# Loads of the residual input in the last stage: four buffers and an early issue in place of two buffers and a late one

**Profiler page.** The page is one execution under the profiler, slowest core; times in us unless marked ns, Lnnn a source line. Parts: engine busy times, 40 slices in busy tenths (PEclk is TensorE's granted clock), DMA queues, the critical chain, the costliest instruction groups (busy, mean ns, idle before and its releaser), DMA issues.

```text
span 2848.9 us, 28428 instructions; the slowest of 8 cores (2833.9 to 2848.9 us)
## 1 busy us (share of the span) xinstructions
PE 2621.3 (92%) x11877; PEld 1200.2 (42%) x12118; DVE 259.5 (9%) x408; ACT 381.0 (13%) x565; POOL 189.1 (7%) x358
## 2 busy tenths in 40 slices
PE   3898999999959999999987999999996999999994
PEld 1444444444424444444433444444443444444441
DVE  3124000000023200000012400000001200000001
ACT  0312110101201210101021201010102111010110
POOL 0000000000000000000000000000000000000000
PEclk9999999999979999999998999999998999999997
DMA  8278999999866798888865778888875698888982
GB/s 149 52 123 131 152 152 153 153 153 152 128 134 120 131 152 153 154 150 153 155 131 123 146 137 154 151 154 153 154 135 120 124 157 154 153 151 153 154 152 67
DMA packets 64784, 400.47 MB, mean 141 GB/s; under 512 B 7041, under 2 KB 7313, under 8 KB 19602
## 3 DMA queue, kind: packets, MB, share of 16 engines
q0 software_dynamic: 52768, 373.32, 76.6%
q1 hardware_dynamic: 11890, 25.31, 3.4%
HBM read 763.51 MB, written 8.39 MB: 271 GB/s over the span
## 4 chain that ended last, share of the span: by engine, by line
PE 87%; DMA 7%; DVE 3%; issue 1%; ACT 1%; SPq 0%; DVEq 0%; ACTq 0%; POOL 0%; POOLq 0%
PE pb L514 62%; PE pb L541 8%; PE pb L446 7%; PE pb L423 6%; DMA xt_r<-xT 5%; PE pb L476 2%; DMA g_sb<-iwT 1%; PE pb L374 1%; DVE s_sb L575 1%; PE pb L400 1%; DVE h_sb L460 1%; ACT t L554 0%; DVE s_sb L561 0%; PE pb L284 0%; SPq L579 0%
## 5 line engine op out<-in xcount | busy, mean ns | idle before, releaser
L514 PE MATMUL pb<-g_sb,wring 128*128 128x512 bf16 x4016 | 880.5, 379 | 4.2
L514 PE MATMUL pb<-h_sb,wring 128*128 128x512 bf16 x4013 | 880.0, 379 | 4.4
L514 PEld LDWEIGHTS pb<-g_sb,wring 128*128 128x128 bf16 x4096 | 400.8, 98 | 483.3
L514 PEld LDWEIGHTS pb<-h_sb,wring 128*128 128x128 bf16 x4096 | 400.6, 98 | 482.7
L446 PE MATMUL pb<-xn_fm,wring 128*128 128x512 bf16 x1002 | 235.9, 386 | 80.7 <-DVE h_sb L460 79.4
L541 PE MATMUL pb<-h_sb,wring 128*128 128x512 bf16 x1001 | 229.1, 389 | 20.4 <-ACT t L554 19.1
L423 PE MATMUL pb<-xn_fm,wring 128*128 128x512 bf16 x1006 | 230.2, 379 | 0.9
L561 DVE TENSOR_TENSOR s_sb<-t,s_sb 128x512 f32<-128x512 bf16 x32 | 22.2, 692 | 2021.4 <-ACT t L554 2018.9
L525 ACT ACTIVATE h_sb<-pb,h2s_c 128x512 bf16<-128x512 f32 x128 | 87.9, 687 | 795.8 <-PE pb L514 786.9
L446 PEld LDWEIGHTS pb<-xn_fm,wring 128*128 128x128 bf16 x1024 | 101.4, 99 | 205.6 <-issue 89.0
L525 ACT ACTIVATE g_sb<-pb,h1s_c 128x512 bf16<-128x512 f32 x128 | 88.0, 687 | 692.9 <-PE pb L514 683.9
(11 more groups left out here) (67 smaller groups left out, 418.3 us busy)
## 6 DMA issues: line engine op xcount, KB each, us to landing
wring<-h1p POOLq DMA_DIRECT2D x128, 1024.0 KB, 9.4
wring<-h2p POOLq DMA_DIRECT2D x128, 1024.0 KB, 9.3
wring<-w1p POOLq DMA_DIRECT2D x32, 1024.0 KB, 9.8
wring<-w2p POOLq DMA_DIRECT2D x32, 1024.0 KB, 11.1
wring<-w3p POOLq DMA_DIRECT2D x32, 1024.0 KB, 8.8
x_ln<-x SPq DMA_DIRECT2D x16, 512.0 KB, 5.7
xt_r<-xT SPq DMA_DIRECT2D x32, 256.0 KB, 4.4
y<-s_sb SPq DMA_DIRECT2D x32, 256.0 KB, 3.1
```

Of the source, the lines that this page charges most:

```text
L514: ii = t.matmul(p[quad[og]][:, :], wring[:, slot, k8, og * 128:(og + 1) * 128], src_sb[:, kk * 8 + k8, :], start=(kk == 0 and k8 == 0), st ...
```

**Old kernel.**

| what | value |
|---|---|
| measured time, median of 3 runs | 2850.02 us |
| the profiled execution: its own time | 2850.51 us |
| the profiled execution: span of the slowest core (core 2) | 2848.9 us |
| spans of the 8 cores | 2833.9 to 2848.9 us |
| mean granted TensorE clock of core 2 | 0.971 of full speed |
| TensorE matmul busy | 2621.3 us, 92% of the span |
| VectorE busy | 259.5 us, 9% |
| ScalarE busy | 381.0 us, 13% |
| bytes moved by the core's DMA | 400.47 MB, mean 141 GB/s |
| chain that ended last, by engine | PE 87%, DMA 7%, DVE 3%, issue 1%, ACT 1% |
| of that, DMA xt_r<-xT | 5% of the span |

**Computes.**

```python
xn = layernorm(x)                                   # x: (4, 4096, 1024)
# attention part, all widths 1024
def rfs(xw):
    dot = einsum('...d,rd->...r', xw, xis[:, None] * proj_matrix)
    corr = (0.5 * sum(xw * xw, -1))[..., None] * xis * xis
    return 1 / sqrt(1024) * exp(xis) * exp(dot - corr)
s = einsum('bsr,or->bso', rfs(xn), rfs(input_weights))
# ffn part, 1024 -> 4096 -> 4096 -> 4096 -> 1024, each tlin is (x @ w.T) * scale
h = silu(tlin(xn, w1)) * tlin(xn, w2)
h = gelu(tlin(h, h1)); h = gelu(tlin(h, h2))
g = silu(tlin(h, w3))
return x + s * g
```

**Patch.**

`xt_r` gets four slots in place of two, each with its own semaphore. The loads of tiles 0 to 3 are issued ahead of the loop over the adds, without regard to the sweep's progress except for the slot's last reader; the load of tile dc+4 is issued behind the store of tile dc. Apart from that, the row of xis goes to its place in `projT_sb` by one casting DMA from GpSimd's queue, in place of a load by SyncE and a copy on VectorE; the matmuls wait for it.

```diff
-        xt_r = sb("xt_r", [128, 2, 512], F32)
+        xt_r = sb("xt_r", [128, 4, 512], F32)
...
-        xis_row = sb("xis_row", [1, R], F32)
...
-        d_xt = [Ctr(nc, stack, f"d_xt{i}", sy) for i in range(2)]
+        d_xt = [Ctr(nc, stack, f"d_xt{i}", sy) for i in range(4)]
...
-        sy.dma_start(xis_row[0:1, :], xis[None, :]).then_inc(d_misc.sem, 16)
-        d_misc.n += 16
-
-        V(lambda: v.memset(projT_sb[:, 8, :], 0.0))
+
+        ms_p8 = V(lambda: v.memset(projT_sb[:, 8, :], 0.0))
...
-        need(v, d_misc, d_misc.n)
-        V(lambda: v.tensor_copy(projT_sb[0:1, 8, :], xis_row[0:1, :]))
+        cast_sem["xisrow"] = Ctr(nc, stack, "cs_xisrow", g)
+        g.wait_ge(cV.sem, ms_p8)
+        g.dma_start(projT_sb[0:1, 8, :], xis[None, :]).then_inc(cast_sem["xisrow"].sem, 16)
+        cast_sem["xisrow"].n = 16
...
             need(t, cast_sem["projT"], 16)
+            need(t, cast_sem["xisrow"], 16)
...
-            for dc in range(8):
-                slot = dc % 2
+            def xt_load(dc):
+                slot = dc % 4
                 need(sy, cV, xt_guard.get(slot, 0))
                 sy.dma_start(xt_r[:, slot, :],
                              xT[dc * 128:(dc + 1) * 128, tok0:tok0 + TS])\
                     .then_inc(d_xt[slot].sem, 16)
                 d_xt[slot].n += 16
+
+            for dc in range(4):
+                xt_load(dc)
+            for dc in range(8):
+                slot = dc % 4
                 need(v, cV, sg_done[dc])
-                need(v, d_xt[slot], d_xt[slot].n)
+                need(v, d_xt[slot], d_xt[slot].n if dc >= 4 else 16 * (d_xt[slot].n // 16))
                 av = V(lambda dc=dc, slot=slot: v.tensor_add(
                     s_sb[:, dc, :], xt_r[:, slot, :], s_sb[:, dc, :]))
                 xt_guard[slot] = av
...
                 d_y[dc].n += 16
                 y_val[dc] = d_y[dc].n
+                if dc + 4 < 8:
+                    xt_load(dc + 4)
```

**After the run.** The edit saved 3.7% of the run time.

The changed kernel takes 2744.85 us against 2851.93 us for the kernel before in the same comparison (medians of all executions). In some executions of either kernel one die is granted a lower clock and the time is much longer, and every other time and ratio here leaves them out: the medians are then 2744.8 and 2848.5 us, and the ratio of the two sets is 0.963, 95% interval 0.9619 to 0.9641. The profiled execution took 2744.85 us, the span of its slowest core (core 7) is 2743.2 us, the spans of the eight cores 2735.9 to 2743.2 us.

A forecast was written before the change was run, and what follows sets the result against it. TensorE bounds the kernel, except where a sweep's final adds hold VectorE. Terms 79.4 + 5 + 24 = 108 us off 2850 give 2742 us; the forecast was 2744 us, 8 times in 10 between 2732 and 2770.

The forecast's parts named there:

- The stops: At the three sweep boundaries, TensorE waiting for banks that VectorE frees in L460 behind the adds: 79.4 us, all to go.
- The slow matmuls behind a stop: The 16 matmuls behind each boundary stop, 5.39 us against 3.62, about 1.8 us each time: about 5 us to go.
- The fear that TensorE without its stops would be granted a lower clock: Over TensorE's 2621 us, mean clock falls from 0.971 to 0.95, costing about 57 us and giving 2799 us.
- The loads at a boundary: Four late loads together take 10 to 12 us, so adds end near 783 us, before L460 is wanted at about 786.
- The margin of TensorE: At boundaries, adds with loads beside weight loads could run until about 790 us, leaving stops of some 4 us each, 2754 us.
- The end: Behind the last sweep, late loads land near 2818.5 to 2820, so the end is about 2825 instead of 2848.9: 24 us saved.
- The start: The xis row moves to the queue behind iwT but is needed only after eight squares and the sums: 0 gained.

**Why the prediction was right.**

**The main cause.** The kernel before issued its eight loads of xT one at a time at the end of each sweep, each behind the store of the tile before, and VectorE sat in its adds for seven such turns, 49 to 61 us at a boundary. Behind them in VectorE's program stand the instructions that free TensorE's banks for the next sweep, and TensorE stopped. With the loads issued ahead these stops, 79.4 us on the slowest core, are 0, and the three sweeps that hold them are 83.5 us shorter, four fifths of the gain of 105.7. Another 18.4 us is the same chain where nothing lies behind it, at the end of the kernel; the last 3.8 us are at the start and in sweep 0. With four buffers but the old order of issue the kernel took 2844.9 us against 2844.8 before, ratio 1.0004; with two buffers and early issue 2746.8, ratio 0.966. So it is the order of issue, not the buffers. With the loads changed and the xis row loaded as before it took 2742.2 us, ratio 0.9639, the whole gain.

**The stops, predicted at 79.4 us.** Right in size and cause. The Trainium skill (PSUM — Partial Sum Buffer, Engine vs sequencer instructions) says that the queues of ScalarE, VectorE and GpSimd are strictly first in, first out; the trace agrees, since L460 started 0.1 us behind the last of the adds (828.15 + 0.69 to 828.96) though its matmuls had been done for over 40 us. The spread of the cores in the profile before says the same: core 1, with 67.9 us of stops, had a span of 2833.9 us, core 4 with 76.7 us one of 2845.3, core 2 with 79.4 us one of 2848.9. After, where no core stops there, the spread is 7.3 us in place of 15.

**The slow matmuls behind a stop, predicted at 5 us.** About right: the three sweeps gained 83.5 - 79.4 = 4.1 us beyond the stops. The first 16 matmuls behind the three stops took 5.2, 5.5 and 5.8 us until the next group started, where 16 at full clock take 3.45, so these groups alone cost 6.1 us; 1.7 us came back in another place, as told below. In the kernel before, the first stop and the 6 us behind it look like this (stretch, its length, busy time and count of PE, PEld, DVE, ACT and POOL, then granted clock, DMA share, GB/s):

```profile
796.00:830.00 34.00, 0.58 (x3) 0.09 (x1) 3.70 (x6) 0.14 (x1) 0.00 (x0) 0.56 0.58 110
830.00:836.00 6.00, 5.28 (x17) 2.05 (x18) 2.08 (x3) 1.23 (x2) 0.00 (x0) 0.64 1.02 337
836.00:845.00 9.00, 8.95 (x42) 4.04 (x42) 3.02 (x5) 1.37 (x2) 1.06 (x2) 1.00 0.71 120
```

While TensorE stands still the granted clock goes to the lower of its two levels, 0.5 of full speed (1.2 of 2.4 GHz): it is 0.50 from 802 us until 834, 3 us after TensorE works again, and from 835.5 us it is 1.00. The mean over the span rose from 0.971 to 0.988. The fear that TensorE without its stops would be granted a lower clock, which would have cost 57 us, didn't come true as a whole: the low clock came with the stops. But a small piece of it is there. On cores 6 and 7 of the changed kernel the clock dips at two of the three boundaries though TensorE doesn't stop, and the feature matmuls take 16.57 us in place of 15.70, 0.87 us more each time:

```profile
770.00:775.00 5.00, 5.00 (x21) 2.12 (x20) 1.39 (x2) 1.91 (x3) 0.00 (x0) 0.85 0.93 322
```

The other six cores don't show it, and neither does any core of the kernel with the loads changed alone. Its cause stays open.

**The loads at a boundary, predicted to let the adds end near 783 us, 15 us after the first.** They ended 13.3 us after it (764.16 to 777.41). All 32 loads of xT, now issued in groups of four, took a median of 7.5 us from issue to landing where one at a time had taken 4.4, but four of them pass in that time.

**The margin of TensorE was underrated.** The prediction counted a stop from the moment that L460 is wanted, about 786 us, and so 4 us each for adds that end at 790. This step was wrong, without harm to the forecast. From 786 us TensorE goes on for three more groups of 16 matmuls, since its groups go through four pairs of banks and it is the sixth group that needs a pair that L460 has to free: before, it stopped only 28.6 us after the first add (830.72 - 34.14 = 796.58, from 768.03). The last of the three:

```profile
792.97 3.62 PE L423 MATMUL pb<-xn_fm,wring 128*128 128x512 bf16 x15
```

With two buffers and early issue the adds held VectorE for 22.2 us, L461 ran 4 us after its matmuls were done, and there was no stop.

**The end, predicted to save 24 us, saved 18.4.** This is the term that was mis-sized. The prediction gave the late loads the time that a load alone had taken there, about 3.4 us, though four of them and four stores are now under way together, and let the fifth add start 4.9 us behind the first and the end come after 11.4 us. Measured: 8.4 and 16.9 us on the slowest core, and 13.4 us at the least on any. SyncE's issues come 1 us apart (a store and a load, 0.4 us each), so the last load is issued 4.0 us behind the first add. It lands 9.16 us later, beside the other loads and four stores, as the chain of the changed kernel shows:

```profile
2730.37 9.16 DMA xt_r<-xT
```

With the change in the last sweep alone, the same code needed 13.2 us on the slowest core, so the code's order isn't all of it. The core pair with the nearest ends waits longest, in the changed kernel and in the one with the loads changed alone:

| cores | ends apart, us | waits of the last adds for loads, us |
|---|---|---|
| 6, 7 (changed kernel) | 0.9 | 7.7, 8.1 |
| 4, 5 (changed kernel) | 2.7 | 6.1, 5.7 |
| 2, 3 (changed kernel) | 2.7 | 5.7, 5.2 |
| 0, 1 (changed kernel) | 4.2 | 5.0, 6.0 |
| 6, 7 (loads changed alone) | 0.2 | 8.3, 8.3 |
| 2, 3 (loads changed alone) | 1.0 | 6.3, 6.9 |
| 4, 5 (loads changed alone) | 1.4 | 7.4, 6.6 |
| 0, 1 (loads changed alone) | 1.9 | 5.6, 6.0 |
| 6, 7 (last sweep alone changed) | 4.4 | 5.5, 5.0 |
| 0, 1 and 2, 3 and 4, 5 (last sweep alone changed) | 8.3 to 8.4 | 4.8 to 5.0 |

The Trainium skill (HBM Reference, Specifications (TRN2)) says that the two cores of a pair share their memory's bandwidth. The table fits that if neighbours in the numbering are the pairs and if equal spans mean equal hours: neighbours that were kept apart by unequal stops now end together, and their last loads meet. That is argued from these rows; no run here shifted one core against its neighbour.

**The start, predicted at 0,** gained 1.9 us, and sweep 0 the same again. These 3.8 us compare core 2 with core 7, and the cores of one execution differ by as much: sweep 0 takes 657.1 us on two cores before and 659.0 to 659.5 on the other six, and 657.1 to 659.8 after, so its 1.9 us are the choice of the core. The first feature matmul is at 100.7 to 104.6 us over the eight cores before and at 100.0 to 102.7 after. Whether the change moved it stays open; the xis row isn't needed for it, since with the old row it was at 98.8 to 102.0 us.

**How near the sum came.** The misses of the terms, 5.6 us too much at the end, 1 too much for the slow matmuls and 3.8 too little at the start and in sweep 0, cancel in part, which is why the sum came out at 105.7 against 108. That part is luck, and so is the last microsecond: the terms added up to 2742 us, the forecast said 2744 without telling where the other 2 come from, and 2744.8 was measured.

**What to carry to other kernels.**

A load issued in program order behind a store that waits for the result of the previous load is serial whatever the number of buffers; look on the issuing engine's timeline for load, add, store, load, and move the issue before adding buffers. The cost of an engine held by such a chain is not its idle time but what stands behind it in its program: here 49 to 61 us of VectorE's hold cost TensorE 22 to 34 us, and a hold of 22 us, with two buffers and early issue, cost nothing. Measure that margin (from the start of the hold to the stop of the bounding engine), get under it, and count the exposed end by itself.

**What the runs showed of the hardware.**

- A 256 KB load of xT took 4.4 us (median) from issue to landing when issued one at a time and 7.5 us in groups of four, so by an estimate from these two medians a group passes about 2.3 times as much in the same time (4 x 4.4 / 7.5), not four times.
- In the kernel before, the longest wait of one add for its load at each boundary, 18.1, 12.9 and 10.5 us on core 2, was for a load issued within 3 us of a 1 MB weight load; the other waits there were 4.1 to 8.7 us. The boundary with the 18.1 also had the longest stop, 34.1 us against 22.8 and 22.4; the longer wait is about half of that difference.
- The granted clock fell to 0.50 while TensorE stood still and was 0.50 in the first 3 us of work behind it; it also fell to 0.85 over 5 us of steady work, on two cores of eight.
- Cores that run the same program drift apart by unequal stops (spans 15 us apart) and come together when the stops go (7.3 us apart); the last loads of the nearest pair then took longest.
